# Eight fp32 macaron blocks on one chip: a new order on every engine, new PSUM homes, low parts by 512 columns, and three native fp32 products

**Profile.** One profiled execution on the slowest core, in us unless ns is written; L12 is line 12 of the kernel. 1 busy time (PEld: TensorE's weight loads), 2 busy tenths in 40 slices (PEclk: granted clock), 3 DMA queues, 4 the chain that ended last, 5 costly groups with the idle time before them and its releaser, 6 DMA issues.

```text
span 169.8 us, 3560 instructions; the slowest of 8 cores (164.7 to 169.8 us)
## 1 busy us (share of the span) xinstructions
PE 145.7 (86%) x1016; PEld 133.9 (79%) x1016; DVE 137.0 (81%) x289; ACT 97.6 (57%) x162; POOL 85.5 (50%) x62
## 2 busy tenths in 40 slices
PE   6618777939999889999999994999988998999980
PEld 6608666829998779999998974999978997889970
DVE  0459999999599963995689899777889788979974
ACT  3127649970886875631086880379751559767820
POOL 0026929942399799745053397040791206807350
PEclk9985899995999999999999999999999999999998
DMA  4799200000000000000000000000120000000225
GB/s 144 165 335 268 80 0 6 0 0 0 4 0 0 4 0 4 0 4 0 2 0 4 2 0 0 4 0 0 55 73 1 2 4 0 0 0 4 86 99 185
DMA packets 5825, 6.52 MB, mean 38 GB/s; under 512 B 560, under 2 KB 4912, under 8 KB 5808
## 3 DMA queue, kind: packets, MB, share of 16 engines
q1 hardware_dynamic: 5248, 5.90, 11.1%
q10 hardware_dynamic: 560, 0.40, 0.9%
HBM read 4.20 MB, written 2.10 MB: 37 GB/s over the span
## 4 chain that ended last, share of the span: by engine, by line
PE 56%; DVE 18%; issue 11%; DMA 6%; ACT 3%; POOL 1%; SPq 1%; DVEq 0%; ACTq 0%; POOLq 0%
PE ps_d L382 6%; DMA w_fv<-in_f_wv 6%; PE ps_b L312 6%; PE ps_d L326 6%; PE ps_a L312 5%; PE ps_b L320 5%; PE ps_c L312 5%; PE ps_c L320 4%; PE ps_a L320 4%; DVE spread L752 4%; PE ps_b L446 3%; DVE z_f L676 3%; DVE z_a L676 2%; PE ps_b L289 2%; DVE gate L710 2%
## 5 line engine op out<-in xcount | busy, mean ns | idle before, releaser
L256 POOL TENSOR_TENSOR res<-res,gate 128x512 f32<-128x512 f32 x9 | 13.2, 1471 | 18.3 <-DVE gate L710 18.3
L834 POOL TENSOR_TENSOR rstd<-var,minus_half 128x4 f32<-128x4 f32 x8 | 8.5, 1067 | 26.6 <-DVE var L672 26.6
L676 DVE TENSOR_SCALAR z_f<-res,neg_mean,rstd 128x256 f32<-128x256 f32 x22 | 17.9, 861 | 0.8 <-POOL rstd L834 0.7
L663 DVE BATCH_NORM_STATS2 stats<-res 128x6 f32<-128x256 f32 x32 | 11.8, 414 | 5.7 <-DMA res<-in_x 5.0
L843 POOL TENSOR_TENSOR res<-res,bo_all 128x1024 f32<-128x1024 f32 x4 | 9.9, 2484 | 7.2 <-DVE z_a L676 4.6
L231 POOL TENSOR_TENSOR mix0k_l<-mix0k,mix0k_h 128x1024 fp32r<-128x1024 f32 x4 | 9.6, 2410 | 7.1 <-ACT mix0k_h L543 7.1
L382 PE MATMUL ps_d<-z_a 128*128 128x256 f32 (+1 forms) x64 | 11.2, 328 | 0.1
L289 PE MATMUL ps_a<-constants,z_f 128*128 128x128 f32 x32 | 6.5, 317 | 5.5 <-ACT z_f L507 4.1
L238 POOL TENSOR_TENSOR act_l<-act_k,act_h 128x1024 fp32r<-128x1024 f32 x4 | 11.2, 2792 | 0.0
L382 PEld LDWEIGHTS ps_d<-z_a 128*128 128x128 f32 x64 | 10.0, 191 | 1.1 <-issue 0.3
L570 ACT ACTIVATE gate<-ps_a 128x1024 f32<-128x1024 f32 x5 | 5.1, 1027 | 9.8 <-PE ps_a L320 9.8
(11 more groups left out here) (205 smaller groups left out, 531.0 us busy)
## 6 DMA issues: line engine op xcount, KB each, us to landing
res<-in_x SPq DMA_DIRECT2D x7, 256.0 KB, 8.6
out<-res SPq DMA_DIRECT2D x7, 256.0 KB, 2.2
res<-in_x ACTq DMA_DIRECT2D x1, 256.0 KB, 3.6
w_fk<-in_f_wk SPq DMA_DIRECT2D x1, 256.0 KB, 5.9
w_fr<-in_f_wr SPq DMA_DIRECT2D x1, 256.0 KB, 9.6
w_fv<-in_f_wv SPq DMA_DIRECT2D x1, 256.0 KB, 9.8
w_k<-in_wk SPq DMA_DIRECT2D x1, 256.0 KB, 8.0
wq_d<-in_wq SPq DMA_DIRECT2D x1, 256.0 KB, 8.4
```

The source lines that it names most:

```text
L256: eng.tensor_tensor(stream, stream, gate[q % 2][:, part, :], ALU.add).then_inc(added[ADD_BY[2 * q + h]].sem, 1)
L663: dve.bn_stats(stats_of[n, b][:, t, :], res[b][:, t, :]).then_inc(stat[n].sem, 1)
L676: dve.tensor_scalar(z[:, t, :], res[b][:, t, :], neg_mean[n, b][:, t:t + 1], rstd[n, b][:, t:t + 1], ALU.add, ALU.mult).then_inc(made.sem, 1)
L834: pool.tensor_tensor(rstd[n, b][:, :], var[n, b][:, :], minus_half[:, :], ALU.pow).then_inc(rstd_made[n].sem, 1)
```

**Old kernel.**

| | before |
|---|---|
| median of 3 runs (lowest to highest) | 169.6 us (169.43 to 170.7) |
| profiled execution, span of its slowest core | 169.8 us (cores 164.7 to 169.8) |
| TensorE matmul busy | 145.7 us (86%), 1016 instructions |
| VectorE busy | 137.0 us (81%), 289 |
| ScalarE busy | 97.6 us (57%), 162 |
| GpSimd busy | 85.5 us (50%), 62 |
| chain that ended last | TensorE 56%, VectorE 18%, issue 11%, DMA 6%, ScalarE 3%, GpSimd 1% |

**Task.**

```python
def ffn(x, W_r, W_k, W_v, mu_r, mu_k):
    x_prev = jnp.concatenate([jnp.zeros((B, 1, C), x.dtype), x[:, :-1, :]], axis=1)
    xr = mu_r * x + (1.0 - mu_r) * x_prev
    xk = mu_k * x + (1.0 - mu_k) * x_prev
    r = jax.nn.sigmoid(jnp.einsum('btc,dc->btd', xr, W_r))
    k = jnp.einsum('btc,dc->btd', xk, W_k)
    return r * jnp.einsum('btc,dc->btd', jnp.square(jax.nn.relu(k)), W_v)

def attention(x, Wq, Wk, Wv, Wo, bo):        # 16 heads of 16 channels
    q, k, v = x @ Wq, x @ Wk, x @ Wv         # each then split into heads
    energy = jnp.einsum('nahd,nbhd->nab', q, k)   # summed over tokens h: 16 x 16 for a sequence
    p = jax.nn.softmax(energy / np.sqrt(HEAD_DIM), axis=2)
    return jnp.einsum('nab,nbsd->nasd', p, v).reshape(N, S, HID) @ Wo + bo

x = x + 0.5 * ffn(layernorm(x), ...)         # x: (32, 512, 256) float32
x = x + attention(layernorm(x), ...)
x = x + 0.5 * ffn(layernorm(x), ...)         # the same weights as in the first
```

**Patch.** The change keeps the arithmetic of the block and its tiling. It does the following:

- Every engine's list is in a new order, and one table (TURNS) says which engine does which piece; semaphores follow from it. Some pieces move: the spread of the softmax goes from VectorE to ScalarE, some scales, roundings and small steps of the norms go to VectorE, ScalarE or GpSimd.
- The table of PSUM homes and of what frees them is new.
- Low parts of mixes, activations and heads are made in pieces of 512 columns; before it was 1,024.
- VectorE applies the gate into PSUM where it also does the FFN addition, and adds out of PSUM; in the last pass both gates of the last tiles come ahead of their additions.
- Pass 0's k and r and pass 7's v are native fp32 products of the operands themselves, with no high and low parts. In pass 7 the last tile's v has a bank of its own.
- The relu goes to a buffer of its own, and both squares read it.
- ScalarE takes the first scales ahead of the rounding of w_fv; w_fr is loaded ahead of sequence 1; the identity is made on the chip.

The core of the diff:

```diff
-NORM_BY = ["act", "dve", "dve", "dve", "act", "dve", "dve", "dve", "dve", "act", "dve", "act", "dve", "act", "dve", "dve"]
-NORM_A_BY = ["act", "dve", "dve", "dve", "act", "dve", "act", "act"]
-MIX_LOW_BY = {"k": ["pool", "pool", "pool", "pool", "pool", "pool", "pool", "dve"], "r": ["pool", "pool", "pool", "pool", "pool", "pool", "dve", "dve"]}
-ACT_LOW_BY = ["dve", "dve", "pool", "pool", "dve", "pool", "pool", "dve"]
-ADD_BY = ["dve", "dve", "pool", "pool", "pool", "dve", "pool", "pool", "pool", "pool", "dve", "pool", "dve", "pool", "dve", "dve", "dve"]
-HEADS_HIGH_BY = ["dve", "dve", "act", "dve"]
+NATIVE = {"k": (0,), "r": (0,), "v": (7,)}
...
+SCALES_FIRST = {(1, 0), (1, 1), (4, 1), (5, 0), (5, 1), (6, 0), (6, 1), (7, 0), (7, 1)}
...
+    "act_low": {"pool": (0, 1, 2, 3, 8, 9, 10, 11, 12, 13), "dve": range(4, 8)},
...
+    "add_ffn": {"dve": (0, 1, 2, 3, 8, 9, 12, 13, 14, 15, 16), "pool": (4, 5, 6, 7, 10, 11)},
...
+    "heads_low": {"dve": (0, 1, 6, 7), "pool": range(2, 6)},
...
+    "mix_low_k": {"pool": (2, 3, 4, 5, 8, 9, 10, 11, 12, 13), "dve": (6, 7, 14, 15)},
+    "mix_low_r": {"pool": range(2, 14), "dve": (14, 15)},
...
+    "scale_k": {"act": (0, 1, 2, 3, 8, 9, 10, 11, 12, 13, 14, 15), "dve": range(4, 8)},
+    "scale_r": {"act": (0, 1, 2, 3, 6, 7, 8, 9, 10, 11, 14, 15), "dve": (4, 5, 12, 13)},
...
+    "zf": {"act": (0, 4, 5, 6, 7, 8, 9, 11, 13, 15), "dve": (1, 2, 3, 10, 12, 14)},
...
+        relu_k = sb("relu_k", [P, N, S])
...
+        def v_tile(q, t):
+
+            return d_high[:, 0, :] if (q, t) == (2 * B - 1, T - 1) else tok(PSUM["v", q][0])[:, t, :]
...
-            ("turn_f", 0): (ps_a, None), ("turn_f", 1): (ps_c, None), ("turn_f", 2): (ps_b, gated.at(0)),
...
-            ("k", 0): (ps_b, None), ("k", 1): (ps_c, mixed["r"].at(1)), ("k", 2): (ps_b, mixed["r"].at(2)),
...
+            ("turn_f", 0): (ps_a, []), ("turn_f", 1): (ps_a, [mixed["r"].at(0, 1)]),
...
+            ("k", 0): (ps_b, []), ("k", 1): (ps_c, [gate_made.at(0)]), ("k", 2): (ps_a, [gate_made.at(1)]),
...
+            ("v", 6): (ps_c, [added.at(4, 1)]), ("v", 7): (ps_c, [added.at(6, 1)]),
...
-        def mix_low(eng, q, j):
-
...
+        def mix_low(eng, q, j, c):
             s = q % 2
-            eng.wait_ge(*mixed_h[j].at(q))
-            eng.tensor_tensor(mix_l[s][j][:, :, :], mix[s][j][:, :, :], mix_h[s][j][:, :, :].bitcast(F32),
-                              ALU.subtract).then_inc(mixed_l[j][MIX_LOW_BY[j][q]].sem, 1)
-
-        def act_low(eng, q):
...
-            load_x(sp, 0, 0)
-            load_weight("fk", f_wk, raw["fk"])
-            load_x(sp, 1, 0); load_x(sp, 1, 1)
...
+            load_x(sp, 0, 0); load_weight("fk", f_wk, raw["fk"]); load_weight("fr", f_wr, raw["fr"]); load_x(sp, 1, 0)
+            load_x(sp, 1, 1); load_weight("fv", f_wv, raw["fv"]); load_x(sp, 2, 0); load_x(sp, 2, 1)
...
+            def k_native(q, c):
+                ps = psum(pe, ("k", q)) if c == 0 else PSUM["k", q][0]
+                pe.wait_ge(*mixed["k"].at(q, c))
+                pe.wait_ge(weight_in["fk"], 16)
+                done = channels(ps, c, [(raw["fk"], mix[q % 2]["k"])], stop=True)
+                if c == N - 1:
...
+            def r_native(q, c):
+                ps = psum(pe, ("r", q)) if c == 0 else PSUM["r", q][0]
+                pe.wait_ge(*mixed["r"].at(q, c))
+                pe.wait_ge(weight_in["fr"], 16)
+                done = tokens(tiles_of(ps), [(mix[q % 2]["r"], raw["fr"])], chunks=[c], stop=True)
+                if c == N - 1:
...
+            def v_native(q, h):
+                v_room(q, h)
+                pe.wait_ge(*act_made.at(q))
+                pe.wait_ge(weight_in["fv"], 16)
+                tokens(lambda t: v_tile(q, t), [(act_k[q % 2], raw["fv"])], range(T)[PARTS[q][h]], stop=True,
+                       firsts=v_firsts(q)).then_inc(v_done.sem(q, h), 1)
...
-            warm(18)
-            pe.wait_ge(constants_in.sem, 16)
-            turn_f(0, 0); turn_f(0, 1); warm(8); k_high(0, 0); k_high(0, 1); turn_f(1, 0); turn_f(1, 1); k_low(0)
...
-            o_low(3, 1); k_high(6, 0); k_high(6, 1); v_high(5, 0); k_low(6); r_high(6, 0); r_high(6, 1); turn_f(7, 0)
-            turn_f(7, 1); r_low(6); v_low(5, 0); v_high(5, 1); v_low(5, 1); v_high(6, 0); v_high(6, 1); k_high(7, 0)
-            k_high(7, 1); k_low(7); r_high(7, 0); v_low(6, 0); v_low(6, 1); r_high(7, 1); r_low(7); v_high(7, 0)
-            v_high(7, 1); v_low(7, 0); v_low(7, 1)
...
+            warm(28)
+            pe.wait_ge(ident_made, 1)
+            turn_f(0, 0); turn_f(0, 1); warm(4); k_native(0, 0); k_native(0, 1); r_native(0, 0); turn_f(1, 0)
+            turn_f(1, 1); r_native(0, 1); v_high(0, 0); v_high(0, 1); v_low(0, 0); v_low(0, 1); k_high(1, 0)
...
+            v_low(6, 0); v_high(6, 1); v_low(6, 1); k_high(7, 0); k_high(7, 1); k_low(7); r_high(7, 0); r_high(7, 1)
+            r_low(7); v_native(7, 0); v_native(7, 1); v_native(7, 2)
...
+                act.activation(relu_k[:, :, :], chan(PSUM["k", q][0]), ACT.Relu, scale=0.5).then_inc(relu_made.sem(q), 1)
...
+            def make_spread(b):
+                act.wait_ge(*inv_made.at(b))
+                act.activation(spread[:, :, :], prob[:, :].unsqueeze(1).to_broadcast([H, GROUP, H]), ACT.Copy,
+                               scale=inv_sum[:, 0:1]).then_inc(spread_made.sem(b), 1)
...
-            split_high("fk"); normalize_f(0, 0); split_high("fv"); split_high("fr"); scale(0, "k", 0); scale(0, "k", 1)
-            split_high("k"); mix_high(0, "k", 0); mix_high(0, "k", 1); scale(0, "r", 0); scale(0, "r", 1); split_high("o")
...
+            normalize_f(0, 0); scale(0, "k", 0); scale(0, "k", 1); scale(0, "r", 0); scale(0, "r", 1)
+            split_high("fv"); relu(0); square_high(0); square(0); scale(1, "k", 0); scale(1, "r", 0); scale(1, "k", 1)
+            scale(1, "r", 1); make_gate(0); mix_high(1, "k", 0); mix_high(1, "r", 0); mix_high(1, "k", 1)
...
             def apply_gate(q, h):
-                tiles = PARTS[q][h]
+
+                part = PARTS[q][h]
                 dve.wait_ge(*gate_made.at(q))
-                dve.wait_ge(*v_done.at(q, min(h, 1) + 1))
-                ps = PSUM["v", q][0]
-                part = gate[q % 2][:, tiles, :]
-                dve.scalar_tensor_tensor(out=part, in0=part, scalar=1.0, in1=tok(ps)[:, tiles, :],
-                                         op0=ALU.add, op1=ALU.mult).then_inc(gated.sem, 1)
+                dve.wait_ge(*v_done.at(q, h))
+                v = v_part(q, part)
+                g = gate[q % 2][:, part, :]
+                dve.scalar_tensor_tensor(out=(v if added.engine(q, h) == "dve" else g), in0=g, scalar=1.0, in1=v,
+                                         op0=ALU.add, op1=ALU.mult).then_inc(gated.sem(q, h), 1)
+
+            def add_ffn(q, h):
+                part = PARTS[q][h]
+                stream = res[FFNS[q][1]][:, part, :]
+                dve.wait_ge(*gated.at(q, h))
+                dve.tensor_tensor(stream, v_part(q, part), stream, ALU.add).then_inc(added.sem(q, h), 1)
...
-            def softmax(b):
...
-                dve.tensor_scalar(spread[:, :, :], prob[:, :].unsqueeze(1).to_broadcast([H, GROUP, H]), inv_sum[:, 0:1], None,
-                                  ALU.mult).then_inc(spread_made.sem, 1)
...
-            stats("1", 0, 0); stats("1", 0, 1); one_less_mu(); moments("1", 0); stats("1", 1, 0); split_low("fk")
-            stats("1", 1, 1); normalize_f(0, 1); moments("1", 1); stats("1", 2, 0); split_low("fr"); mix_prev(0, "k", 0)
...
+            stats("1", 0, 0); stats("1", 0, 1); moments("1", 0); smalls("1", 0); make_shift(dve, "1", 0)
+            normalize_f(0, 1); split_high("fr"); split_high("fk"); mix_prev(0, "k", 0); mix_prev(0, "k", 1)
+            stats("1", 1, 1); stats("1", 1, 0); moments("1", 1); smalls("1", 1); mix_prev(0, "r", 0)
+            mix_prev(0, "r", 1); make_shift(dve, "1", 1); normalize_f(1, 0); normalize_f(1, 1); stats("1", 3, 0)
...
+            mix_low(dve, 7, "r", 0); mix_low(dve, 7, "k", 1); apply_gate(6, 0); mix_prev(7, "r", 1); apply_gate(6, 1)
+            add_ffn(6, 0); add_ffn(6, 1); mix_low(dve, 7, "r", 1); apply_gate(7, 0); add_ffn(7, 0); apply_gate(7, 1)
+            apply_gate(7, 2); add_ffn(7, 1); add_ffn(7, 2)
...
-            root("1", 0); split_low("fv"); root("1", 1); split_low("k"); mix_low(pool, 0, "k"); split_low("o")
-            mix_low(pool, 0, "r"); root("1", 2); root("1", 3); mix_low(pool, 1, "k"); mix_low(pool, 1, "r"); root("a", 0)
...
+            root("1", 0); one_less_mu(); split_low(pool, "fr"); split_low(pool, "fk"); root("1", 1)
+            pool.wait_ge(*zf_made.at(1, 1)); split_low(pool, "fv"); act_low(pool, 0, 0); act_low(pool, 0, 1)
+            root("1", 2); make_shift(pool, "1", 2); mix_low(pool, 1, "k", 0); mix_low(pool, 1, "k", 1)
+            mix_low(pool, 1, "r", 0); mix_low(pool, 1, "r", 1); root("a", 0); make_shift(pool, "a", 0)
```

(168 more changed lines are left out.)

818 lines of the change are left out of this document (452 added, 366 removed).

**Predicted.** The prediction took TensorE to bound the middle, chains through all engines the head and tail, and VectorE to set the pace from 13 to 39 us. Sum: 169.6 - 4 - 1 - 3 - 2 + 1.8 = 161.4, say 161 us, range 154.5 to 167.

**Outcome.** The edit saved 9.9% of the run time.

| | before | after |
|---|---|---|
| median, measured side by side (runs) | 170.15 us (4) | 153.51 us (4) |
| ratio after/before, 95% interval | | 0.9006 (0.8959 to 0.9053) |
| span of the profiled execution | 169.8 us | 151.9 us |
| TensorE busy | 145.7 us, 1016 instructions | 144.5 us, 1008 |
| VectorE busy | 137.0 us, 289 | 113.2 us, 287 |

The change took off 16.6 us.

The account below looks back on a forecast made before the run.

Parts of the forecast that it names:

- Head: Start of the kernel: scales no longer wait for w_fv's rounding, native k needs no high part; first product about 4 us earlier.
- Stretch to 39 us: From 13 to 39 us: VectorE is full, loses some work but takes roundings; 1 us back of TensorE's idle 6.1.
- Middle: Between the ends: smaller low parts, spread off VectorE and new order fill TensorE's gaps; 3 of 24 us idle back.
- Native products: Three native fp32 products on TensorE, 2,048 columns each: each adds 0.6 us, in all 1.8.
- Tail: Pass 7's v to the last addition: two last gates ahead of additions, out of PSUM, one tile last; 2 us back.
- The way to the slower side: First 40 us and middle: full VectorE becomes the bound, head and tail gains are eaten; 171.5 us, chance of slower 0.04.

**Why the prediction was wrong.**

The main cause of the measured 16.6 us is that VectorE is no longer held off by GpSimd. In the kernel before, VectorE's normalizations, spreads and roundings from SBUF to SBUF, and its low parts and additions with both inputs in SBUF, stood still, counted as busy, until GpSimd's running instruction had ended. Its statistics, from SBUF to SBUF too, did not (396 to 428 ns all through). With GpSimd's long instructions narrowed to 16 columns of each row, TensorE reading high parts in place of the missing low ones, and every engine's order as before, the old kernel took 156.8 us, a ratio of 0.918 (0.912 to 0.925) to the kernel before beside it. That is 14.0 us of the 17.0 that the change's own ratio of 0.901 gives by the same reckoning; VectorE's busy time went from 137.0 to 113.6 us at the same instruction count. The same narrowing in the changed kernel brought nothing that can be measured (0.902 against 0.901), and VectorE's busy time there went only from 113.2 to 112.4 us.

The chain of waits of the kernel before shows these stops where they paced TensorE:

```profile
19.54 1.41 issue
20.95 1.67 DVE z_f L676 x2
...
32.19 1.40 issue
33.59 2.46 DVE z_f L676
...
54.79 2.04 DVE z_a L676
...
60.94 2.02 DVE spread L752
...
99.86 0.50 DVE heads_t_h L778
100.36 2.35 issue
...
102.96 2.13 DVE spread L752
...
125.74 2.21 DVE spread L752
...
146.05 1.93 issue
147.98 0.72 DVE z_f L676 x2
```

Unhindered, a spread takes 0.27 us, a normalization 0.41 and two of them 0.73; the "issue" at 100.36 is time inside a rounding that took 2.93 us for 0.69. The stops are 3.1 us at 32.19 to 36.05 us (3.86 on the chain for 0.73), 1.6 at z_a, 5.5 at the three spreads, 2.2 at the rounding, and about 2.4 and 2.1 in two groups of four normalizations (5.33 us from 17.29 us on, of which 3.08 on the chain for 0.73, and 3.47 us from 145.23 us on; four take 1.37 unhindered). That is about 17 us, against 14.6 us that the change took out between the first product and the last pass's v. The sum shows where the stops stood and does not measure what they cost, since behind a stop that is gone another wait may end last; the measure is the 14.0 us of the kernel with GpSimd narrowed. TensorE's clock adds a part: after the stretch from 32.3 to 37.5 us, in which it had been busy for only 2.59 of 5.20 us, the granted clock was 0.57 in the mean from 38.21 to 41.60 us (0.50, the level of 1.2 GHz, from 40 to 42 us), and 16 products took 3.39 us there that take 1.93 at 2.4 GHz. In the changed kernel the granted clock is 1.00 in the mean from 15.35 to 144.73 us, and in the old kernel with GpSimd narrowed it is 1.00 from 26 to 39 us.

The Trainium skill, "SBUF — State Buffer", section "Who interferes with whom", says that VectorE shares one pair of SBUF ports with GpSimd as an exclusive lock, held for the whole instruction, and that copy, cast and tensor_scalar in their two-port modes and a tensor_tensor with both inputs in SBUF take part in it. The trace agrees: the normalization and the spread are tensor_scalar (2499 ns at most for 396 at least, 2198 for 274), the rounding heads_t_h is a cast (2932 at most for 693), the addition is a tensor_tensor (1040 in the mean, 688 with GpSimd narrowed), and scalar_tensor_tensor with an operand in PSUM keeps its 740 ns.

How the change does it, with each part undone in the changed kernel:

- It places GpSimd's pieces beside VectorE's PSUM work, with nine waits that guard no data. Without the waits the kernel took 157.0 us, 2.9 us more, and the normalization z_f rose from 408 to 565 ns.
- It takes operands out of SBUF or off VectorE: the addition out of PSUM, the spread on ScalarE. With both undone it took 156.1 us, 2.0 us more, with the additions at 1094 ns in place of 683. The two were not undone apart.
- It makes low parts of 512 columns. With 1,024 it took 157.0 us, 3.0 us more, by lateness: VectorE's busy time stayed (113.5 us), and TensorE waited 1.7 us for GpSimd's low parts in place of 0.3.
- All of these undone together took 164.7 us, 10.6 us more, where one by one they add up to 7.9. The three parts without the waits, put into the old order (with the heads' low parts left at 1,024 columns), gave 4.3 us only, and z_f still took 722 ns. So in the old order these parts alone do not free VectorE.

Point by point:

- *Head: 4 us.* The mechanism was right (the scales no longer stand behind w_fv, native k needs no high part), the size was 2.6: first product at 15.35 us in place of 17.98. What was left out is that the input of the first normalization still sets the beginning; the changed kernel's chain starts with the load of x until 7.16 us. About 0.7 us more lies in the change's own list (an estimate): the first half of the mix, begun at 13.90 us, was ready at about 14.65, but TensorE was busy with warm-up products from 13.65 to 15.56.
- *Stretch to 39 us: 1 us, because VectorE is full.* This is the step that failed: VectorE, busy for 25.6 of 26 us, was taken for full, so only 1 of TensorE's 6.1 idle us was to come back. Those 25.6 us were partly standing still: with GpSimd narrowed and the old order kept, VectorE was busy for 21.8 us from 13 to 39 us and TensorE for 24.1, in place of 19.9. The lines that would have told were in the trace before: z_f at 861 ns in the mean on VectorE for a tile that ScalarE did in 597, and a spread of 16x128 elements at 1650 ns. TensorE now idles for none of the 6.1 us.
- *Middle: 3 us of TensorE's 24 idle us.* The same step, and the spread was named only as work moved. From the first product to the last pass's v the forecast was 1 + 3 less 1.2 for the two native products of the first pass, 2.8 us; it was 14.6.
- *Native products: 0.6 us dearer each.* A little more: v of pass 7 takes 3.70 us (144.73 to 148.43) in place of 2.88, 0.8 us dearer.
- *Tail: 2 us, less 0.6 for native v.* 0.8 in all. From the last product to the end of the last addition it was 2.84 us before and is 1.19, so the new order of gates and additions gave 1.65, a little less than forecast, and native v took 0.8 of it.
- *The way to the slower side (VectorE becomes the bound, the native products remain, 171.5 us; 169.6 and its 1.8 make 171.4):* did not come; VectorE is busy for 75% of the span, TensorE for 95%.

What stays open: narrowing GpSimd's instructions also makes its low parts early, and no run separates the two in the old order. In the kernel before, TensorE's waits that the trace puts on GpSimd's low parts add up to 1.2 us, and GpSimd's own work is 1% of the chain that ended last (one low part of 2.39 us at 25.25 us). So being late is the small part there, by the trace and not by a run. The 2.8 us (0.918 against 0.902) between the two orders without long GpSimd work belong to the order, the homes, the moved pieces and the native products together; they were not split.

**What to carry to other kernels.**

An engine that looks 98% busy may be standing still: compare the mean of one instruction with the shortest of the same shape, before you call the engine the bound. If VectorE's normalizations, roundings or additions in SBUF are sometimes several times their shortest length, lay GpSimd's timeline beside them; then place GpSimd's long instructions beside VectorE's work with a PSUM operand, even with a wait that guards no data (2.9 us here), and read from PSUM where there is a choice. Slicing GpSimd's work was a poor cure here: with 256 columns a piece the old kernel gained 2.1 us, where GpSimd kept short gave 14.0, while GpSimd's busy time rose from 85.5 to 100.6 us and TensorE's waits for its low parts from 1.2 to 5.1.

**What the hardware showed that was not expected.**

- A small instruction is hurt most for its size: a spread of 16x128 elements takes 274 ns alone and took up to 2,198 behind GpSimd, and three of them stood on the chain of the kernel.
- Not every SBUF instruction of VectorE is held: the statistics of 128x256 elements took 396 to 428 ns in the kernel before, also while a low part of GpSimd ran.
- The slowing goes both ways. GpSimd's low part of 1,024 columns, mostly 2.4 us, took 3.39 us at 155.29 us in the kernel before, while VectorE's low part, begun at 154.47, ran until 156.41.
- Slices of GpSimd need not let VectorE in between. With 256-column slices one addition of VectorE stood from 64.08 to 68.98 us, through GpSimd's slices from 64.25 to 68.43, while no normalization took over 1,357 ns. Why the one waited for all slices and the others did not is not known.
- Native fp32 products of 128x256 cost TensorE 3.70 us for eight against 2.88 us for the 24 fp32r products in their place, so pass 7's v costs 0.8 us more and does without its high and low part; what that saved was not measured by itself.
